# Second sweep of a graph kernel: the root of the norm on VectorE instead of GpSimd, and root and norm moved ahead of an addition

### What is the reference?

```python
def reference(x, src, dst, edge_type_16, edge_type_8, ...):      # x is 3125 x 256, 50000 edges
    x = x + _L0_gnn_ref(_layernorm(x), ...)
    x = x + _L0_ffn_ref(_layernorm(x)[None], ...)[0]
    x = x + _L1_gnn_ref(_layernorm(x, axis=-1), relvectors, w_ih, w_hh, b_ih, b_hh, src, dst, edge_type_16)
    x = x + _L1_ffn_ref(_layernorm(x, axis=-1)[None], W1, b1, Wg, bg, Wd, bd)[0]
    return x

def _layernorm(x, axis=-1, eps=1e-05):
    m = jnp.mean(x, axis=axis, keepdims=True)
    v = jnp.var(x, axis=axis, keepdims=True)
    return (x - m) / jnp.sqrt(v + eps)

def _L1_gnn_ref(h, ...):                                         # third line of reference()
    msg = h[edge_src] + relvectors[edge_rel]
    red = jax.ops.segment_sum(msg, edge_dst, num_segments=h.shape[0])
    return _gru_cell(red, h, w_ih, w_hh, b_ih, b_hh)

def _L1_ffn_ref(x, W1, b1, Wg, bg, Wd, bd):                      # fourth line
    H = jax.nn.gelu(x @ W1 + b1, approximate=False)
    probs = jax.nn.softmax(H @ Wg + bg)                          # the best of 8 experts takes the row
    ...
```

### What does the change do?

The GpSimd power is taken out. VectorE computes the inverse root itself: it shifts the bits of the variance right by one, subtracts them from a constant (the guess), and runs three Newton steps of three instructions each, every one waiting on a semaphore for the one before. The normalisation follows at once, so root and norm now stand ahead of `add` 1, one-hots 0 and `add` 2. After the sweep GpSimd waits for the ring's last sums and does one small multiplication.

```diff
--- before.py
+++ after.py
@@ -119,6 +119,8 @@
     m.wincol = sb("wincol", [EP, 1])
     m.rounds = sb("rounds", [1, 2], I32)
     m.zeros = sb("zeros", [P, 1])
+    m.half = sb("half", [P, 2])
+    m.past_ring = sb("past_ring", [P, 2])
     m.ps = ctx.enter_context(nc.psum_tensor("ps", [P, 8, 512], F32))
 
     def carve(whole, start, *shape):
@@ -1217,11 +1219,11 @@
     def sem(name):
         return ctx.enter_context(nc.semaphore("c_" + name))
 
-    (gh_in, rel_task, red, rz_task, n_task, rz_read, gate_step, pre, tanhed, mix_step, x_turned, x_step, varied,
-     rooted, normed, h_turned, evacuated, hid_task, gelued, logit_task, logit_read, brz_ready,
+    (gh_in, rel_task, red, rz_task, n_task, rz_read, gate_step, pre, tanhed, mix_step, x_turned, x_step, root_step,
+     normed, h_turned, evacuated, hid_task, gelued, logit_task, logit_read, brz_ready,
      lt_done, lb_task, flipped, rowed) = (sem(s) for s in (
          "gh_in", "rel_task", "red", "rz_task", "n_task", "rz_read", "gate_step", "pre", "tanhed", "mix_step",
-         "x_turned", "x_step", "varied", "rooted", "normed", "h_turned", "evacuated", "hid_task", "gelued",
+         "x_turned", "x_step", "root_step", "normed", "h_turned", "evacuated", "hid_task", "gelued",
          "logit_task", "logit_read", "brz_ready",
          "lt_done", "lb_task", "flipped", "rowed"))
     s, loaded, stored = m.sweep1, m.weights_in, m.rows_stored
@@ -1259,26 +1261,20 @@
         s.start_gather(g)
         g.wait_ge(m.h_stored, 16 * NB)
         s.walk_gather(g)
-        has_var = Level(g, "c_has_var", 1)
 
         def turn(i, stages):
-            sweep, root = stages[0], stages[2]
+            sweep = stages[0]
             for p in range(2):
                 if p == 1 and last_sweep(i):
                     sweep = False
                 if sweep:
                     s.gather_start(g, p)
                     s.gather_rows(g, 2 * p)
-                if p == 1 and root:
-
-                    if isinstance(i, int) and i == NIT:
-                        g.wait_ge(s.summed, s.ring_free.reg)
-                    g.wait_ge(varied, has_var.reg)
-                    has_var.up()
-                    g.tensor_tensor(rstd, mv[:, 1:2], half_neg, ALU.pow).then_inc(rooted, 1)
                 if sweep:
                     s.gather_rows(g, 2 * p + 1)
-        turns(g, turn, 4, tail=1)
+        turns(g, turn, 0, tail=1)
+        g.wait_ge(s.summed, s.ring_free.reg)
+        g.tensor_tensor(m.past_ring[:, 1:2], m.half_neg[:, 0:1], m.half_neg[:, 0:1], ALU.mult)
 
     def tensor(pe):
         s.start_sums(pe)
@@ -1457,9 +1453,17 @@
         v.tensor_tensor(m.brz, m.bih[:, 0:4], m.bhh[:, 0:4], ALU.add).then_inc(gate_step, 1)
         v.wait_ge(gate_step, 1)
         v.tensor_scalar(m.brz, m.brz, 0.5, None, ALU.mult).then_inc(brz_ready, 1)
-        (xt, xs, lg, rl, rzr, nt, gs, th, ms, root, kp, ghi) = (Level(v, "c_v" + n, k) for n, k in (
+        (xt, xs, lg, rl, rzr, nt, gs, th, ms, rs, kp, ghi) = (Level(v, "c_v" + n, k) for n, k in (
             ("xt", 1), ("xs", 1), ("lg", 1), ("rl", 1), ("rzr", 1), ("nt", 1), ("gs", 2), ("th", 1),
-            ("ms", 1), ("root", 1), ("kp", 1), ("ghi", 16)))
+            ("ms", 1), ("rs", 1), ("kp", 1), ("ghi", 16)))
+
+        half, bits = m.half[:, 0:1], rstd.bitcast(I32)
+
+        def root_op(op, *args):
+
+            op(*args).then_inc(root_step, 1)
+            v.wait_ge(root_step, rs.reg)
+            rs.up()
 
         def turn(i, stages):
             sweep, cell, back, hid, logit = stages
@@ -1496,21 +1500,24 @@
                 v.bn_aggr(mv, stats).then_inc(x_step, 1)
                 v.wait_ge(x_step, xs.reg)
                 xs.up()
-                v.tensor_scalar(mv[:, 1:2], mv[:, 1:2], EPS, None, ALU.add).then_inc(varied, 1)
+                root_op(v.tensor_scalar, mv[:, 1:2], mv[:, 1:2], EPS, None, ALU.add)
+                root_op(v.tensor_scalar, bits, mv[:, 1:2].bitcast(I32), 1, None, ALU.logical_shift_right)
+                root_op(v.tensor_scalar, bits, bits, -1.0, float(0x5f3759df), ALU.mult, ALU.add)
+                for _ in range(3):
+                    root_op(v.tensor_scalar, half, rstd, mv[:, 1:2], rstd, ALU.mult, ALU.mult)
+                    root_op(v.tensor_scalar, half, half, -0.5, 1.5, ALU.mult, ALU.add)
+                    root_op(v.tensor_scalar, rstd, rstd, half, None, ALU.mult)
+                if not first(i, 4):
+                    v.wait_ge(h_turned, kp.reg)
+                    kp.up()
+                v.tensor_scalar(hn.rearrange("p (o d) -> p o d", o=1), m.x[:, one(i - 3), :], mv[:, 0:1], rstd,
+                                ALU.subtract, ALU.mult).then_inc(normed, 1)
             if sweep:
                 s.add(v, 1, low)
             if more:
                 s.one_hots(v, i + 1, 0)
             if more:
                 s.add(v, 2, high)
-            if back:
-                if not first(i, 4):
-                    v.wait_ge(h_turned, kp.reg)
-                    kp.up()
-                v.wait_ge(rooted, root.reg)
-                root.up()
-                v.tensor_scalar(hn.rearrange("p (o d) -> p o d", o=1), m.x[:, one(i - 3), :], mv[:, 0:1], rstd,
-                                ALU.subtract, ALU.mult).then_inc(normed, 1)
             if cell:
 
                 v.wait_ge(rz_read, rzr.reg)
```

### What did one profiled run look like?

How to read it: one execution, slowest core, us unless ns; L and a number is a source line. 1 busy time by engine, 2 the same in 40 slices (tenths; PEclk the granted TensorE clock), 3 DMA queues, 4 the chain that set the end, 5 groups by cost and what they waited for, 6 DMA issues and landing times.

```text
span 1412.6 us, 27212 instructions
## 1 busy us (share of the span) xinstructions
PE 1220.7 (86%) x8404; PEld 1063.7 (75%) x8404; DVE 570.3 (40%) x2008; ACT 359.2 (25%) x979; POOL 886.6 (63%) x935
## 2 busy tenths in 40 slices
PE   4367788888988898878888999999999999669996
PEld 4245677767776777757788999999999999558886
DVE  6334455555445555341233344443443443332221
ACT  8001222222223222350012222222222223302221
POOL 2677777777777776017767777777777770014442
PEclk9567899999899999985678999999999999859999
DMA  8421122222222222133333444444444442475552
GB/s 253 124 53 51 50 56 66 65 56 63 64 56 65 65 57 58 35 116 97 106 86 110 137 135 131 142 128 136 145 123 138 145 124 74 136 263 183 182 187 91
DMA packets 94027, 153.64 MB, mean 109 GB/s; under 512 B 33377, under 2 KB 64556, under 8 KB 93840
## 3 DMA queue, kind: packets, MB, share of 16 engines
q0 software_dynamic: 37504, 102.29, 25.0%
q1 hardware_dynamic: 56464, 50.61, 11.3%
HBM read 123.66 MB, written 28.77 MB: 108 GB/s over the span
## 4 chain that ended last, share of the span: by engine, by line
PE 42%; POOL 24%; issue 14%; DMA 9%; DVE 5%; ACT 1%; DVEq 1%; POOLq 0%; ACTq 0%; SPq 0%
POOL work L517 12%; POOL region L517 11%; PE ps L1741 8%; DMA region<-h_table,src_now 5%; PE ps L856 4%; PE ps L1351 3%; PE ps L551 3%; DMA work<-g_table,src_now 3%; PE ps L1354 3%; PE ps L544 2%; PE ps L930 2%; PE ps L1727 2%; PE ps L873 2%; PE ps L1375 2%; PE ps L1296 2%
## 5 line engine op out<-in xcount | busy, mean ns | idle before, releaser
L517 POOL DMA_INDIRECT region<-h_table,src_now x392 | 392.9, 1002 | 122.9 <-issue 122.9
L517 POOL DMA_INDIRECT work<-g_table,src_now x392 | 384.6, 981 | 119.1 <-issue 112.9
L551 PE MATMUL ps<-region 128*128 128x48 f32 x1568 | 223.4, 291 | 28.6 <-DMA region<-h_table,src_now 27.0
L544 PE MATMUL ps<-work 128*128 128x128 f32 x784 | 156.0, 322 | 102.4 <-DMA work<-g_table,src_now 75.7
L551 PEld LDWEIGHTS ps<-region 128*128 128x128 f32 x1568 | 208.9, 208 | 41.2 <-DMA region<-h_table,src_now 32.3
L544 PEld LDWEIGHTS ps<-work 128*128 128x128 f32 x784 | 114.4, 206 | 142.8 <-DMA work<-g_table,src_now 93.8
L647 DVE TENSOR_TENSOR region<-region,ps 128x128 f32 x392 | 112.8, 288 | 220.5 <-PE ps L544 155.8
L856 PE MATMUL ps<-work 128*128 128x256 f32 x400 | 115.1, 439 | 2.5 <-ACT work L994 2.5
L1741 PE MATMUL ps<-region,work 128*128 x512 | 116.5, 381 | 0.0
L653 DVE TENSOR_TENSOR region<-region,ps 128x96 f32 x98 | 24.9, 255 | 203.8 <-PE ps L556 198.3
L1741 PEld LDWEIGHTS ps<-region,work 128*128 128x128 f32 x512 | 95.6, 192 | 11.9
(11 more groups left out here) (237 smaller groups left out, 1707.4 us busy)
## 6 DMA issues: line engine op xcount, KB each, us to landing
rows<-work SPq DMA_DIRECT2D x25, 512.0 KB
region<-in_Wd SPq DMA_DIRECT2D x8, 1024.0 KB, 11.8
work<-g_table,src_now POOLq DMA_INDIRECT x392, 2.5
region<-h_table,src_now POOLq DMA_INDIRECT x392, 2.8
work<-in_xT SPq DMA_DIRECT2D x5, 640.0 KB, 9.2
h_table<-work SPq DMA_DIRECT2D x25, 128.0 KB, 1.8
gh_table<-edges SPq DMA_DIRECT2D x25, 128.0 KB, 2.2
region<-gh_table SPq DMA_DIRECT2D x25, 128.0 KB
```

The costliest lines, as they stand in the source:

```text
L517: g.indirect_dma_start(self.ring[:, j, :], None, self.table, bass.IndirectOffsetOnAxis(ap=self.m.src_now[:, j:j + 1], axis=0)).then_inc(se ...
L544: mm = pe.matmul(m.ps[:, k % 2, (j % SG) * P:(j % SG + 1) * P], self.ring[:, j, :], m.hot0[:, j % (2 * SG), :], start=True, stop=True)
L551: pe.matmul(m.ps[:, k % 2, c * GWIN:(c + 1) * GWIN], self.ring[:, j, c * P:(c + 1) * P], m.hot1[:, j, :], start=(j % SG == 0), stop=(j % S ...
```

### What were the times without the change?

| | before |
|---|---|
| time, median of 3 (lowest to highest) | 1411.05 us (1409.24 to 1413.41) |
| time of the profiled execution | 1415.01 us |
| its span | 1412.6 us |
| busy share PE / PEld / DVE / ACT / POOL | 86% / 75% / 40% / 25% / 63% |
| mean granted TensorE clock | 0.906 of full speed |
| chain that ended last, by engine | PE 42%, POOL 24%, issue 14%, DMA 9%, DVE 5% |
| L517 POOL gathers of the second sweep | x392, 392.9 us busy, mean 1002 ns; 122.9 us idle before them, all "issue" |
| root, L1278 POOL | x25, 538 / 555 / 577 ns (min / median / max), first at 712.8 us, last at 1209.3 us |

### What was expected?

The prediction took GpSimd's gather queue to bound the second sweep, TensorE close behind: 22 turns at about 0.75 us give 16 us, less about 2 us in the tail, net 14 us, so 1397 us, range 1391 to 1404.

### Did it help?

Change in run time: -1.1%.

| | before | after |
|---|---|---|
| time, median of 4 (lowest to highest) | 1412.23 us (1409.24 to 1414.46) | 1397.67 us (1392.26 to 1398.74) |
| ratio after / before | | 0.9891, 95% interval 0.9867 to 0.9914 |
| span of the profiled execution | 1412.6 us | 1397.0 us |
| chain that ended last, by engine | PE 42%, POOL 24%, issue 14%, DMA 9% | PE 61%, POOL 15%, issue 9%, DMA 4% |
| first turn behind the first root to the last turn with gathers (20 turns) | 436.4 us | 416.7 us |

The changed kernel is 14.6 us faster by the medians. The last two rows are read from the start of TensorE's transposes of the normalised block (L1306 before, L1302 after), which marks a turn: at 723.59, 1159.96 and 1211.09 us before, at 722.46, 1139.17 and 1196.69 us after.

A forecast was written before the change was run, and what follows sets the result against it.

The forecast's parts named there:

- The bound: gathers set the pace, TensorE is close behind: In the second sweep 16 gathers with their issue fill 20 us of a 21.45 us turn; TensorE is busy 21.08 us.
- 0.87 us of wait, root and issue: In GpSimd's stream each turn, 0.43 us wait, 0.56 us root and 0.18 us issue go; a 0.30 us gap stays.
- The first turns: Among the 22 turns with sweep and root, slower first turns and TensorE's pace leave about 0.75 us each, 16 us.
- VectorE's slack swallows the chain: Eleven more VectorE operations, 3.0 us, and the norm, 0.4 us, fit in 4.16 us idle before the third group's addition.
- The tail costs 2 us: After the last gathers TensorE waits for the norm; 3.0 us replacing 0.8 us on GpSimd costs about 2 us in all.
- The way to no gain: VectorE's chain lengthens three gathers a turn by 0.28 us each, cancelling 0.87 us: 1413 us; chance within 0.3% 0.08.

### Why was the prediction right, and which of its terms were off?

The forecast was 1397 us (1391 to 1404), faster by 14 us net; 1397.67 us was measured, against 1412.23 us before. Its direction and its bound held, but two of its terms were too small, and that they cancelled was luck.

- **Main cause of the outcome.** In the kernel before GpSimd, which works through its stream in order, stopped issuing gathers until VectorE had the block's variance, and TensorE then waited for those gathers. Taking that wait alone out of the kernel before, by putting the root behind the 16th gather, with its work and VectorE's order left as they were, gave 1393.98 us, ratio 0.9882 (0.9841 to 0.9923): as much as the whole change with 0.9891. The changed kernel gains more than that in the sweep and loses as much again in the tail. Of the 19.7 us that the 20 turns of the sweep lost by the traces, 14.3 us are this wait (436.4 to 422.0 us) and 5.3 us the rest, down to 416.7 us. That rest is put down to the root's work in GpSimd's stream: a power of the same size put back into the changed kernel, not waiting for the variance, cost 6.9 us (1404.59 us), though by its trace only 3.4 us of it in the 17 steady turns.
- **The bound: gathers set the pace, TensorE is close behind.** Right. A steady turn of 21.34 us in the mean became 20.69 us, and TensorE is busy in all of it. The forecast took 0.87 us of wait, root and issue out of GpSimd's stream in a turn and let TensorE's pace and the slower first turns leave 0.75 us. In the 17 steady turns it was 0.65 us, about half of it the wait (0.32 us, with the root moved behind the 16th gather) and half the rest.
- **The first turns.** Mis-sized, and in the wrong direction: the forecast took them to give less than the others since TensorE is slower there. They gave 8.5 us in three turns. There the root waited 2.08, 4.13 and 0.61 us, not 0.43 us as in the turn that the sum was read from. A slow TensorE makes the variance late, the late variance holds the gathers, and the held gathers make TensorE wait, behind which its granted clock was lower (0.63 for 9.3 us behind a wait of 1.85 us). With the wait gone, turns of 26.88 and 23.16 us became 20.69 us each; the first, 23.52 us, did not change (23.66 us). With such a wait put back into the changed kernel in front of a power, which itself cost time, these turns took 26.92 and 23.64 us again. A late gather of another origin can do the same: in the changed kernel with a power put back that waits for no variance, two gathers of over 2 us were followed by a turn of 25.11 us.
- **VectorE's slack swallows the chain.** Right, by little. Eleven operations were put at 3.0 us and took 3.62 us, with 0.33 us more before the norm; of 4.16 us of idle time 0.35 us are left. With root and norm behind the third group's addition the kernel took 1543.56 us; with only the norm there 1395.13 us. So the chain must stand ahead, and the norm may stand in either place.
- **The tail costs 2 us.** This is the term that failed most: by the traces it costs 6.4 us, and with the root of the last three turns back on GpSimd the kernel took 1390.05 us, 7.6 us less. From the end of the eps to the norm 0.89 us became 4.05 us. TensorE had only 1.3 us of slack there (before, the norm ended at 1188.69 us and TensorE came for it at 1190.02 us), and the longer chain stands ahead of the gates too. Each of the last three turns became 2.2 to 2.5 us longer, 7.1 us together, and the turn ahead of them 0.7 us shorter; the forecast had 2 us for all, which is the price of one such turn.
- **The way to no gain: VectorE's longer chain lengthens three gathers of a turn by 0.28 us each.** It did not come. In the steady turn that was read, gathers beside the chain kept 0.95 us; the one beside the one-hots went from 1.23 to 1.40 us, and this hid behind TensorE's own pace.

The 20 turns of the sweep gave 19.7 us where the forecast had 16 us for all 22, and the tail took 6.4 us where it had 2 us. The net stood right by that, and not by each of its terms.

The waits in the tail, in the kernel after (TensorE's turn of the block, and the gate step behind it):

```profile
1170.93 0.41 PE L1302 MATMUL ps<-ident,work 128*128 128x128 f32 x2 [1.80 <-DVE work L1513]
...
1173.91 0.68 PE L1325 MATMUL ps<-region 16*128 16x128 f32 x4 [0.73 <-ACT work L1400]
```

### What carries over to other kernels?

Where an engine that works in order issues the transfers that feed another one, look first for a wait of that stream on the consumer's own progress: it closes a loop, costs little in a steady turn (0.32 us here) and much wherever the consumer is slow. Before moving the work to another engine, try to move it to a later place in the same stream where its input is long there: here that gave the same gain as eleven added VectorE operations, without the longer tail. And work out a moved chain's price separately for the turns behind the steady part, from the slack that the consumer has there, for that slack can be a fraction of what the steady turn shows.

### What did the runs show of the hardware?

- GpSimd and its own semaphore: behind a power of 0.56 to 0.59 us the next gather began after 0.17 to 0.18 us where GpSimd did not wait for the power's end, and after 0.80 us where it did. The Trainium skill, "GPSIMD Engine Reference", section "Instruction dispatch", says that completion gates what waits on the instruction's semaphore and does not hold back the next instruction; the two gaps agree with this.
- A gather beside VectorE's one-hots took 1.18, 1.40 or 2.04 us instead of 0.95 us; what sets the size was not tested. The Trainium skill, "SBUF — State Buffer", section "SBUF: two separate sides", tells of a port pair that VectorE and GpSimd take from each other for a whole instruction, and counts VectorE operations with two inputs in SBUF among those that take it, though only against a GpSimd operation that reads SBUF. The traces agree in part: in the run with the root behind the 16th gather the gather beside the one-hots is longer, but the one beside the two-input operations L1544 and L1547 is not. That the port is the cause was not tested.

```profile
907.13 1.18 POOL L517 DMA_INDIRECT region<-h_table,src_now  x1 [0.30 <-issue]
907.40 0.27 DVE L622 TENSOR_TENSOR region<-iota,region 128x128 bf16<-128x128 f32 x1
...
908.60 0.47 DVE L1544 TENSOR_TENSOR region<-region 128x256 f32<-128x256 f32 x1
908.61 0.95 POOL L517 DMA_INDIRECT region<-h_table,src_now  x1 [0.30 <-issue]
```

- TensorE's clock can multiply a small wait. With root and norm behind the addition (one run) it waited 2.22 us in a turn, after which 16 matmuls took 3.58 us instead of 1.91 us, near the ratio of the two levels (1.2 and 2.4 GHz), and the mean granted clock from 787 to 1139 us was 0.78 instead of 1.00. The 2 us that were expected for each turn became turns of 24.3 and 30.5 us instead of 20.69 us. In the kernel before, a wait of 1.85 us was followed by 9.3 us at a granted clock of 0.63. Not every wait does this: with a power put back that waits for the variance, TensorE waited 1.0 to 1.1 us for a gather in each steady turn, and the turn from 1101.48 us kept a clock of 1.00.
